# One-tensor forms for five small VectorE instructions, and three fewer unread products in each of four tails

### What does this kernel compute?

```python
# --- layer 0: x is (16, 512, 64, 64) ---
def l2norm(v, axis): return v / (1e-6 + jnp.linalg.norm(v, axis=axis, keepdims=True))
f = gn(x).reshape(B, C, H * W)                 # group norm, 32 groups of 16 channels
b = l2norm(bases, axis=1)                      # 512 channels x 64 bases
for _ in range(3):
    attention = softmax(einsum('bcn,bck->bnk', f, b), axis=2)
    attention_normed = attention / (1e-6 + sum(attention, axis=1))
    b = einsum('bcn,bnk->bck', f, attention_normed)
    b = l2norm(b, axis=1)
x = x + einsum('bck,bnk->bcn', b, attention).reshape(x.shape)
# --- layer 1 ---
h = prune(relu(bn1(depthwise3x3(gn(x)) + dw_b)), 4.0)      # zero a channel whose max is under 4.0
h = prune(relu(bn2(pointwise1x1(h) + pw_b)), 0.001)
return x + h
```

### Which lines change?

Four small `tensor_tensor` and one `scalar_tensor_tensor` become `tensor_scalar`: the first operand is read as a tensor, the second as a per-partition scalar. Values, operands, order and semaphores are the same. `WARM_NORM`, the number of unread 128x128x512 products issued in the tails of stages one and two of each image, goes from 15 to 12: three fewer in each of four tails, twelve in all.

```diff
-WARM_NORM = 15
+WARM_NORM = 12
...
-                dve.tensor_tensor(dev, mv[:, 0:1], gm[:, 0:1], ALU.subtract).then_inc(dif_ok, 1)
+                dve.tensor_scalar(dev, mv[:, 0:1], gm[:, 0:1], None, ALU.subtract).then_inc(dif_ok, 1)
                 dve.wait_ge(dif_ok, nth(dif_ok, batch, t + 1))
-                dve.tensor_tensor(dev, dev, dev, ALU.mult).then_inc(a_dev, 1)
+                dve.tensor_scalar(dev, dev, dev, None, ALU.mult).then_inc(a_dev, 1)
...
             def shift_a(batch, t):
                 dve.wait_ge(a_pow, nth(a_pow, batch, t + 1))
-                dve.scalar_tensor_tensor(nb_a[t], gm[:, 0:1], -1.0, s_a[t], ALU.mult, ALU.mult).then_inc(a_nb, 1)
+                dve.tensor_scalar(nb_a[t], gm[:, 0:1], s_a[t], -1.0, ALU.mult, ALU.mult).then_inc(a_nb, 1)
...
                 dve.wait_ge(rt_ok, nth(rt_ok, b, s + 1))
-                dve.tensor_tensor(den, den, rt, ALU.add).then_inc(den_ok, 1)
+                dve.tensor_scalar(den, den, rt, None, ALU.add).then_inc(den_ok, 1)
```

### What does the profiler show before the change?

The page is one execution under the profiler, slowest core; times in us unless marked ns, Lnnn a source line. Parts: engine busy times, 40 slices in busy tenths (PEclk is TensorE's granted clock), DMA queues, the critical chain, the costliest instruction groups (busy, mean ns, idle before and its releaser), DMA issues.

```text
span 685.0 us, 16836 instructions; the slowest of 8 cores (680.4 to 685.0 us)
## 1 busy us (share of the span) xinstructions
PE 595.2 (87%) x7331; PEld 336.3 (49%) x7331; DVE 456.3 (67%) x692; ACT 365.5 (53%) x521; POOL 187.2 (27%) x134
## 2 busy tenths in 40 slices
PE   0444979999999999989967969999999999999993
PEld 0413764757544445444434864757454444444441
DVE  4789674627569999884668756346469999821333
ACT  0457452212328888767446834122327988776553
POOL 1542112332004554401120502323202765410000
PEclk9975999999999999999999989999999999999997
DMA  8800010004366632712616230000365542002333
GB/s 259 300 2 1 3 64 2 3 1 103 97 151 153 153 98 65 247 41 83 220 40 232 91 96 2 3 1 6 121 183 145 162 124 61 21 23 102 122 124 122
DMA packets 28411, 65.58 MB, mean 96 GB/s; under 512 B 5898, under 2 KB 14130, under 8 KB 26930
## 3 DMA queue, kind: packets, MB, share of 16 engines
q1 hardware_dynamic: 27760, 64.35, 31.8%
q10 hardware_dynamic: 578, 0.15, 0.1%
HBM read 35.82 MB, written 17.83 MB: 78 GB/s over the span
## 4 chain that ended last, share of the span: by engine, by line
PE 43%; DVE 37%; DMA 7%; issue 6%; ACT 5%; POOL 1%; SPq 0%; DVEq 0%; ACTq 0%
PE banks L1474 14%; DVE banks L1038 12%; PE banks L1299 8%; PE banks L1332 7%; DVE feat L970 4%; DVE feat L1066 4%; DVE bn_s L822 4%; PE banks L1339 3%; DMA pad<-x 3%; PE banks L1447 3%; DVE pad L999 3%; PE banks L1315 2%; DMA y<-feat 2%; DMA att<-pad 2%; DVE small L845 1%
## 5 line engine op out<-in xcount | busy, mean ns | idle before, releaser
L1474 PE MATMUL banks<-pix,w 128*128 128x512 f16 x768 | 169.9, 381 | 1.5 <-ACT work L660 1.0
L1447 PE MATMUL banks<-pad,diag 64*64 64x512 f16 x648 | 147.0, 380 | 1.6 <-DMA att<-pad 1.6
L1449 PE MATMUL banks<-att,diag 64*64 64x512 f16 x648 | 147.1, 380 | 0.0
L1451 PE MATMUL banks<-att,diag 64*64 64x512 f16 x648 | 147.1, 380 | 0.0
L1453 PE MATMUL banks<-pad,diag 64*64 64x512 f16 x648 | 147.0, 380 | 0.0
L1474 PEld LDWEIGHTS banks<-pix,w 128*128 128x128 f16 x768 | 74.8, 99 | 91.6 <-issue 3.0
L1447 PEld LDWEIGHTS banks<-pad,diag 64*64 64x64 f16 x648 | 67.2, 107 | 60.5 <-issue 7.5
L559 POOL TENSOR_TENSOR pix<-work,pix 128x1024 f16<-128x1024 f32 x32 | 68.3, 2135 | 89.1 <-ACT pix L668 89.1
L1038 DVE SCALAR_TENSOR_TENSOR banks<-feat,small,banks 128x1024 f32<-128x1024 f32 (+1 forms) x72 | 91.2, 1270 | 1.5
L678 ACT ACTIVATE att<-banks,c,i 128x512 f32<-128x512 f32 x64 | 49.3, 776 | 58.9 <-PE banks L1474 46.8
L1453 PEld LDWEIGHTS banks<-pad,diag 64*64 64x64 f16 x648 | 67.1, 107 | 6.0
(11 more groups left out here) (217 smaller groups left out, 1057.4 us busy)
## 6 DMA issues: line engine op xcount, KB each, us to landing
stage<-x SPq DMA_DIRECT2D x32, 512.0 KB, 5.8
y<-feat SPq DMA_DIRECT2D x64, 256.0 KB, 3.1
att<-pad SPq DMA_DIRECT2D x128, 82.5 KB, 2.4
pad<-x SPq DMA_DIRECT2D x3, 2048.0 KB, 12.4
stage<-x SPq DMA_DIRECT2D x2, 2048.0 KB, 10.6
stage<-x SPq DMA_DIRECT2D x2, 1024.0 KB, 8.3
att<-x SPq DMA_DIRECT2D x1, 2048.0 KB, 21.5
feat<-x SPq DMA_DIRECT2D x1, 2048.0 KB, 21.5
```

The costliest lines, as they stand in the source:

```text
L1447: mm(out[1][0:H], diag[0:H, t % 2, ws, i, 0, :], img16[0:H, xs, r + HR:r + ROWS, dx:dx + WW], start=first, stop=end)
L1449: mm(out[1][H:P], diag[0:H, t % 2, ws, i, 1, :], swap[0:H, k_sw, xs, dy:dy + HR, dx:dx + WW], start=first, stop=end)
L1451: mm(out[0][0:H], diag[H:P, t % 2, ws, i, 1, :], swap[H:P, k_sw, xs, dy:dy + HR, dx:dx + WW], start=first, stop=end)
L1474: ins = mm(pw_ps[n], w16[:, t, ws, u * P:(u + 1) * P], hid[:, j, t, hs, :], start=(t == 0 and ws + hs == 0), stop=(t == T - 1 and ws == 1))
```

### What were the times without the change?

| | us |
|---|---|
| median of 3 timings | 703.23 |
| lowest and highest | 688.28, 706.54 |
| profiled execution, its own time | 687.05 |
| its span on the slowest core (all cores 680.4 to 685.0) | 685.0 |
| busy: TensorE matmul, VectorE, ScalarE, GpSimd | 595.2, 456.3, 365.5, 187.2 |
| denominator's addition (L952), 6 instructions | 3.6 |
| norm's shift (L845), 8 instructions | 13.1 |
| norm's deviation and its square (L833, L835), 8 each | 1.3, 1.3 |

### Faster or slower?

The kernel needs nearly the same time, 0.45% less.

| | before | after |
|---|---|---|
| median of 15 timings, us | 688.34 | 685.15 |
| lowest, us | 685.52 | 682.68 |
| profiled execution, its own time, us | 687.05 | 684.04 |
| span on the slowest core, us | 685.0 | 682.2 |
| busy: TensorE matmul, VectorE, ScalarE, GpSimd, us | 595.2, 456.3, 365.5, 187.2 | 592.8, 452.7, 365.0, 192.0 |

The ratio of after to before is 0.9955, with a 95% interval of 0.9939 to 0.9971: 3.1 us less, with 2.0 to 4.2 us inside the interval. The median of three that stands ahead of the prediction, 703.23 us, held executions in which the cores of one die ran slower; the ratio leaves such executions out on both sides.

What follows compares the result with a forecast made beforehand. In four tails TensorE waits for a serial chain ending on VectorE; in the opening ScalarE and VectorE wait for a small norm instruction. 2.7 + 1.3 = 4.0 us, from the lowest timing, 688.28 us, to about 684, range 680 to 702.

Steps and rivals of the forecast that it cites:

- The tails: Four softmax tails before the transposes: the denominator's addition stops waiting, 0.67 us in each, 2.7 us in all.
- The unread products: Same tails, TensorE: fifteen end just as transposes become ready; twelve end 0.68 us sooner, neither capping the gain nor opening a gap.
- The forecast way to end slower, a falling clock: TensorE idles before the transposes; half of each following 11 us of logits at half speed, 700 us; chance of slower 0.03.
- The opening: Fourth channel tile's shift, 2.90 us beside GpSimd: ScalarE's 1.28 us wait for it goes, counted as 1.3 us.
- The larger delay of the opening: Opening: it ends with the same GpSimd instruction that the next VectorE subtraction needs, so nothing was counted.

### Why was the prediction right on the time and wrong on one of its two terms?

**The main cause of the outcome.** The kernel went from 688.34 to 685.15 us (ratio 0.9955, 0.9939 to 0.9971) because, in the tails of the first two softmax stages of each image, the one-element addition that forms the denominator (L952) no longer waits for GpSimd's diagonal product: 0.82 us became 0.21 us, and the transposes on TensorE came 0.60 us sooner after GpSimd's power, 2.00 us instead of 2.60, in all four tails of all eight cores. That is 2.4 us of the measured 3.1. The new addition and the shorter run of unread products, without the norm's edits, gave the whole of it: ratio 0.9950 (0.9932 to 0.9967). Keeping the old addition, with twelve products, and letting GpSimd's product wait until the bases were scaled gave 0.16 us for the same addition and a ratio of 0.9960 (0.9945 to 0.9975), so the form mattered only through GpSimd.

**The tails: right in mechanism, a little too large.** The prediction put 0.67 us on each, from 0.82 us less the 0.15 us of another small instruction that ran beside a GpSimd product. That one has a constant as its second operand (and the GpSimd instruction beside it is a subtraction, not a product). The new form, with a second operand read per partition, takes 0.21 us, so each tail gave 0.60 us, and the sum was 2.4 us and not 2.7.

**The unread products: right.** The prediction held that fifteen end just as the transposes become ready, and that twelve neither cap the gain nor open a gap. With the new addition and fifteen products the distance fell only to 2.37 us (ratio 0.9988, 0.9974 to 1.0002); with twelve products and the old addition it stayed at 2.60 us (ratio 1.0006, 0.9993 to 1.0019). So neither edit has the whole gain alone: 0.23 us a tail come with the addition's form, nothing with fewer products, and 0.60 us with both. The forecast way to end slower, a falling clock, didn't come: the granted clock in the 11 us behind each of the four tails was 1.00 (2.4 GHz) with the changed kernel, and also with the old addition and twelve products, where TensorE had idled 0.82 us.

**The opening: wrong.** The prediction counted 1.3 us there, since the shift for the fourth channel tile (2.90 us beside a GpSimd subtraction) would no longer wait and VectorE and ScalarE would move up. The step that failed is the assumption that what follows the shift on VectorE is free to run. The shift did fall to 0.21 us, but two instructions later the 64x64 product rose from 0.25 to 2.62 us and ended with the same subtraction; the opening took 97.68 us, against 97.65 before. ScalarE did come about 1.0 us sooner, and GpSimd's last subtraction then waited for a VectorE subtraction instead (4.49 us instead of 3.41). From the last small power on GpSimd ahead of the shift to the first tail, the changed kernel is 0.25 us shorter (73.31 us instead of 73.56), but 0.28 us had been spent ahead of that power, on five small instructions that are 0.06 us slower each in the new form. With the norm's three edits alone the kernel took 0.9999 of the time before (0.9985 to 1.0012). With the 64x64 product of the changed kernel reading a copy of its source in PSUM instead of SBUF, the product took 0.28 us and the opening was 1.4 us shorter: the 1.3 us were there to be had, but not by this change.

**The larger delay of the opening: right.** The prediction counted nothing for the 6.39 us of the third tile's shift, since VectorE's next subtraction needs the same GpSimd instruction to end. So it was: the shift fell to 0.21 us, the subtraction behind it rose from 1.21 to 7.35 us, and although ScalarE started on that tile 5.9 us sooner, the opening stayed as long as it was. The question that was asked here, what VectorE runs next, wasn't asked at the fourth tile.

**The forecast time: near, in part by luck.** 684 us was forecast and 685.15 us measured. The forecast gain was 4.0 us, of which the 1.3 us of the opening weren't there and 0.3 us of the tails weren't either; the rows explain 2.4 us of the measured 3.1. A range of 680 to 702 us couldn't have told the two sums apart.

**What decides whether a VectorE instruction waits here.** The rows sort as follows, each beside a GpSimd `tensor_tensor` that reads SBUF.

- Two tensors in SBUF: waits (0.82 against 0.16 us).
- `tensor_scalar` on one element per partition: doesn't wait (0.21 us beside GpSimd and alone, 0.15 us with a constant).
- `tensor_scalar` on 64 or 4096 elements per partition, read from SBUF and written there: waits (2.62 against 0.25 us, 4.92 against 2.41 us).
- `tensor_scalar` from PSUM: doesn't wait (0.28 us for the 64x64 product; 0.75 us for the tail's scaling of 128x512, beside GpSimd and alone).
- Another instruction that reads one wide tensor in SBUF: doesn't wait. The reduction of 128x512 takes 0.68 us when it starts beside a GpSimd subtraction and 0.69 us at most without one:

```profile
130.21 1.16 POOL L536 TENSOR_TENSOR att<-work,att 128x512 f16<-128x512 f32 x1 [7.70 <-ACT att L720]
130.71 0.68 DVE L883 TENSOR_REDUCE small<-work 128x8 f32<-128x512 f32 x1
```

The prediction took the one-element case for all one-tensor forms. The wide `tensor_scalar` is also the fast one: 4096 elements per partition in 2.41 us are 1.7 per ns, where VectorE's two-tensor subtraction does 2560 in 2.83 us, 0.9 per ns. The Trainium skill's page "SBUF — State Buffer", section "Who interferes with whom", says that a VectorE instruction with two SBUF inputs contends with a GpSimd instruction that reads SBUF, that one with at most one SBUF input outside the two-port modes doesn't, and that `tensor_scalar` can enter such a mode. The traces agree with the first by the addition's 0.82 us against 0.16 us, and with the second by the reduction's 0.68 us and the one-element form's 0.21 us. That the wide `tensor_scalar` is in a two-port mode and the one-element one isn't is inferred, from 2.62 us against 0.28 us from PSUM and from the rate above; no run here shows the mode itself, nor where between 1 and 64 elements the line lies.

**What stays open.** The tails explain 2.4 us and the ratio says 3.1, with an interval from 2.0 to 4.2 us; the two other runs that shorten the tails and leave the opening as it was lie at 2.8 us (GpSimd's product moved away) and 3.4 us (the addition's form and twelve products alone) by their ratios. So the ratios say 0.1 to 1.0 us more than the rows; whether that comes from somewhere isn't settled, and each interval reaches the time that the rows give. Between the first image's last tail and the second's first, the cores of one and the same execution differ by up to 6 us, which hides it: before, 309.2 to 314.8 us pass from the power of the first image's first tail to that of the second image's first.

### What carries over to other kernels?

A tiny VectorE instruction with a duration of several of its siblings' is a wait, and the first thing to look at is what GpSimd runs at that moment. Before counting the wait as gained, read the next VectorE instructions: if one of them waits for the same GpSimd instruction, the wait only moves to it. And where TensorE is kept busy with unread products while it waits, their number has to be cut with the wait, or they become the new limit.

### What did the runs show of the hardware that wasn't expected?

- A wide `tensor_scalar` from SBUF to SBUF waits for GpSimd to the end of its instruction, although it reads one tensor: 2.62 against 0.25 us (64x64), 4.92 against 2.41 us (128x4096). A reduction of 128x512 from SBUF, which reads one tensor too, doesn't (0.68 us).
- `tensor_scalar` on one element costs more when its second operand is read per partition: 0.21 us, against 0.16 us for `tensor_tensor` and 0.15 us with a constant. Where no GpSimd instruction is in the way, the old form is the faster one.
- GpSimd's own instruction waits as well: 4.49 us for the subtraction that takes 3.1 us elsewhere, when VectorE's two-tensor subtraction (68.01 to 70.83 us) had started first.
